# Issuing the value products of two key tiles together, with four probability buffers, in the full attention stage

## The edit

With `causal` false, `pt` has four slots in place of two. The main list of `halfstep` then has the value products of tiles kt-2 and kt-1 after the second unit of each even kt from 2 on, and those of the last two tiles at the end; before, those of tile kt-1 stood after the second unit of every kt from 1 on. The rest is spread over the list by cost as before, and what is left of it goes in ahead of the last pair, where it went ahead of the last value product. ScalarE waits for the value product of four tiles back before it writes `pt`. The causal stage keeps its order and its two slots.

```diff
+def slots(causal):
+    return 2 if causal else 4
+
+
 def halfstep(causal, j, first, last):
     smax_j = j + 2
+    group = slots(causal) // 2
...
     for kt, hp in units:
         main.append((2, ("unit", kt, hp)))
-        if hp == 1 and kt > 0:
-            main.append((4, ("values_in", kt - 1)))
-
-    main.append((4, ("values_in", key_tiles(causal, j) - 1)))
+        if hp == 1 and kt > 0 and kt % group == 0:
+            main += [(4, ("values_in", kt - group + g)) for g in range(group)]
+
+    tiles = key_tiles(causal, j)
+    final = ("values_in", tiles - group)
+    main += [(4, ("values_in", tiles - group + g)) for g in range(group)]
     cost = lambda x: COST.get(x[1], 0)
-    whole, rest = sum(c for c, _ in main[:-1]), sum(map(cost, ev))
+    whole, rest = sum(c for c, _ in main[:-group]), sum(map(cost, ev))
     left = min(rest, LEFT * COST["smax"])
     order, spent, at_main = [], 0, 0
     for c, x in main:
-        now = rest if x == main[-1][1] else (rest - left) * at_main / whole
-        while ev and (spent < now or x == main[-1][1]):
+        now = rest if x == final else (rest - left) * at_main / whole
+        while ev and (spent < now or x == final):
             spent += cost(ev[0])
             order.append(ev.pop(0))
         order.append(x)
         at_main += c
...
-        pt = sb("pt", [P, 2, QH, HALF])
+        pt = sb("pt", [P, slots(causal), QH, HALF])
...
-                                                  v[:, j // 2, kt, h, :], pt[:, kt % 2, h, lo:HALF],
+                                                  v[:, j // 2, kt, h, :], pt[:, kt % slots(causal), h, lo:HALF],
...
-                            if not (isinstance(m, int) and m < 2):
-                                act.wait_ge(S["pv_done"], m - 1)
+                            if not (isinstance(m, int) and m < slots(causal)):
+                                act.wait_ge(S["pv_done"], m + 1 - slots(causal))
                         lo = first_col(j, kt)
-                        nc.scalar.activation(pt[:, kt % 2, 2 * hp:2 * hp + 2, lo:HALF], ps_s[:, hp, :, lo:HALF],
+                        nc.scalar.activation(pt[:, kt % slots(causal), 2 * hp:2 * hp + 2, lo:HALF], ps_s[:, hp, :, lo:HALF],
                                              ACT.Exp).then_inc(S["exp_done"], 1)
```

## The computation

```python
B, L, D, H, HD = 8, 1024, 256, 16, 16
x = x + attn_a(layernorm(x))           # causal, head gates, output projection
x = x + ffn(layernorm(x))              # top 512 of 1024 tokens of a batch element
x = x + attn_b(layernorm(x))           # full attention, the stage changed
x = x + ffn(layernorm(x))

def attn_b(e):
    q, k, v = split(e @ w_qkv)                               # (B, H, L, HD) each
    scores = einsum('bnqd,bnkd->bnqk', q, k) / sqrt(256)
    probs = softmax(scores, axis=-1)
    return einsum('bnqk,bnkd->bnqd', probs, v)               # heads joined
```

## Baseline

| | |
|---|---|
| time, median of 3 runs | 4513.04 us (4510.37 to 4516.92) |
| span of the profiled execution | 4510.4 us |
| TensorE matmul busy | 3818.2 us (85%) |
| VectorE busy | 3099.4 us (69%) |
| ScalarE busy | 2104.7 us (47%) |
| GpSimd busy | 831.5 us (18%) |
| value products of the full attention (L826, `b_ps_c`) | 4096 instructions, 545.9 us busy |
| score units (L809, `b_ps_s`) | 2048 instructions, 612.6 us busy |
| products for the maxima (L751, `b_ps_m`) | 2048 instructions, 703.1 us busy |
| maxima on VectorE (L901, `b_part_max`) | 2048 instructions, 1284.2 us busy, 230.0 us idle before them |
| exp on ScalarE (L847, `b_pt`) | 1024 instructions, 990.4 us busy, 510.5 us idle before them |

### Profiler output for the unedited kernel

One profiled execution on the slowest core, in us unless ns is written; L12 is line 12 of the kernel. 1 busy time (PEld: TensorE's weight loads), 2 busy tenths in 40 slices (PEclk: granted clock), 3 DMA queues, 4 the chain that ended last, 5 costly groups with the idle time before them and its releaser, 6 DMA issues. The chain is left out here.

```text
span 4510.4 us, 76203 instructions
## 1 busy us (share of the span) xinstructions
PE 3818.2 (85%) x22040; PEld 1756.6 (39%) x22040; DVE 3099.4 (69%) x7130; ACT 2104.7 (47%) x2661; POOL 831.5 (18%) x775
## 2 busy tenths in 40 slices
PE   2389889889888899679638999999999999998597
PEld 1144444444444444346422333333333333332364
DVE  5366656666666666667347888788788888885773
ACT  3044434444444444444223666566566566667442
POOL 2211111111111111046310111111111111110454
PEclk6599999999999999889857999999999999999798
DMA  4433333333333333023234333333333333330134
GB/s 147 83 56 57 60 60 68 64 59 57 60 60 63 56 56 56 20 71 97 70 99 63 60 59 60 55 58 56 57 56 56 57 56 56 56 56 20 56 117 126
DMA packets 204831, 293.07 MB, mean 65 GB/s; under 512 B 38948, under 2 KB 148392, under 8 KB 198312
## 3 DMA queue, kind: packets, MB, share of 16 engines
q1 hardware_dynamic: 192168, 254.75, 29.7%
q0 software_dynamic: 12288, 33.57, 2.6%
HBM read 185.97 MB, written 100.67 MB: 64 GB/s over the span
## 5 line engine op out<-in xcount | busy, mean ns | idle before, releaser
L901 DVE TENSOR_REDUCE b_part_max<-b_ps_m 128x1 f32<-128x512 f32 x2048 | 1284.2, 681 | 230.0 <-PE b_ps_m L751 222.5
L847 ACT ACTIVATE b_pt<-b_ps_s 128x1024 f32<-128x1024 f32 x1024 | 990.4, 1023 | 510.5 <-PE b_ps_s L809 510.0
L901 DVE TENSOR_REDUCE a_part_max<-a_ps_m 128x1 f32<-128x512 f32 (+3 forms) x1536 | 767.4, 548 | 236.4 <-PE a_ps_m L751 130.3
L847 ACT ACTIVATE a_pt<-a_ps_s 128x1024 f32<-128x1024 f32 (+3 forms) x768 | 601.4, 808 | 607.8 <-PE a_ps_s L812 375.0
L751 PE MATMUL b_ps_m<-b_kst,b_qst 96*128 96x512 bf16 x2048 | 703.1, 392 | 58.2 <-DVE b_part_max L901 33.1
L809 PE MATMUL b_ps_s<-b_qst,b_kst 99*128 99x512 bf16 x2048 | 612.6, 383 | 28.2 <-ACT b_pt L847 11.7
L826 PE MATMUL b_ps_c<-b_pt,b_v 128*32 128x512 f32 x4096 | 545.9, 605 | 1.0 <-ACT b_pt L847 1.0
L751 PE MATMUL a_ps_m<-a_kst,a_qst 96*128 96x512 bf16 (+3 forms) x1536 | 480.6, 346 | 60.4 <-DMA a_kst<-a_k_scratch 23.8
L809 PE MATMUL a_ps_s<-a_qst,a_kst 99*128 99x512 bf16 (+3 forms) x1536 | 434.5, 346 | 86.1 <-DMA a_qst<-a_mparts 60.2
L751 PEld LDWEIGHTS b_ps_m<-b_kst,b_qst 96*128 96x128 bf16 x2048 | 170.7, 97 | 668.8 <-DVE b_part_max L901 447.1
L826 PE MATMUL a_ps_c<-a_pt,a_v 128*32 128x512 f32 (+3 forms) x3072 | 328.7, 500 | 0.0
(11 more groups left out here) (181 smaller groups left out, 4424.7 us busy)
## 6 DMA issues: line engine op xcount, KB each, us to landing
a_qst<-a_q_scratch SPq DMA_DIRECT2D x192, 128.0 KB, 5.6
a_kst<-a_k_scratch SPq DMA_DIRECT2D x192, 128.0 KB, 5.9
b_qst<-b_q_scratch SPq DMA_DIRECT2D x192, 128.0 KB, 5.7
b_kst<-b_k_scratch SPq DMA_DIRECT2D x192, 128.0 KB, 6.0
ht_scratch<-n_hts SPq DMA_DIRECT2D x16, 1024.0 KB, 3.9
a_ht<-ht_scratch SPq DMA_DIRECT2D x16, 1024.0 KB, 4.9
b_ht<-ht_scratch SPq DMA_DIRECT2D x16, 1024.0 KB, 4.9
a_q_scratch<-a_parts SPq DMA_DIRECT2D x96, 128.0 KB, 2.4
```

What stands on the lines that cost most here:

```text
L847: nc.scalar.activation(pt[:, kt % 2, 2 * hp:2 * hp + 2, lo:HALF], ps_s[:, hp, :, lo:HALF], ACT.Exp).then_inc(S["exp_done"], 1)
L901: nc.vector.tensor_reduce(part_max[:, js % 2, h, i, c:c + 1], o[:, 0:keys], AX_X, ALU.max).then_inc(done, 1)
```

## A guess before measuring

The prediction took TensorE to bound the full attention stage, with VectorE close behind; 51 us of waits for exp minus 16 us saved gave +35 us, stated as 4546 us, with a range of 4500 to 4588 us.

## Timing with the edit

The edit cost 1.8% of the run time.

The changed kernel takes 4596.11 us (median of 4 runs, 4593.62 to 4602.0) beside 4513.15 us before: slower by 83 us, a ratio of 1.0183 with a 95% interval of 1.0169 to 1.0197. The forecast was 4546 us, slower, within 4500 to 4588: the direction came, the size was more than double the 33 us forecast.

What follows compares the result with a forecast made beforehand.

Steps and rivals of the forecast that it cites:

- the six units at the head: At the head of a half-step, six units in a row replace waits for exp already there, so nothing was added.
- TensorE sets the pace: In the full attention stage TensorE is busy for 124.35 of 128 us, VectorE for 107.98 and ScalarE for 79.03.
- no matmul is saved: The change takes no matmul away; it was only to save switches into and out of value products, some 0.1 us each.
- the two value products of a pair don't become neighbours: Within a half-step, two or three smax items fall between a pair's two products; only the last pair stays adjacent.
- the adjacent pair saves 0.25 us: The last pair of each half-step saves at most 0.25 us, 16 us over 64 half-steps.
- a run of four units waits about 0.7 us for exp: With two score halves, the third unit starts at 1.76 us instead of 1.3, the fourth at 2.73 instead of 2.41.
- projections and bank waits soften both runs: Two runs of four in a half-step, softened by projections and waits for banks: 0.8 us for both, 51 us in all.
- The sum itself: Over the full attention stage, 51 us of added waits minus 16 us saved by adjacent pairs gives +35 us.

## Review

### Why the direction was right and the size wrong

The main cause: with four units (six at the head of a half-step) and no value product between them, units wait until exp has freed one of the two score halves, and TensorE, which paces the full attention stage, stands still. With exp shortened to half of its columns in both kernels, the distance between changed and former order fell from 83 us to 8 us (4507.6 against 4499.7 us); that edit added nothing else but a fill of `pt` of 3.5 to 6.9 us ahead of each attention. In the half-steps j = 2 and j = 3, which have neither projections nor products for v, it fell from 60 us to 9 us. With VectorE's maxima taken over half of the keys instead it stayed at 81 us (4542.7 against 4461.6 us). With four buffers and the old order the kernel took 4514.7 us, as before.

The step that failed is a term put at nothing: that the six units at the head of a half-step only take over waits for exp that are there already. The head waited 0.25 to 0.3 us longer in every kind of half-step, some 19 us of the 48 us by which the forecast fell short. The other terms fell short by less, all to the same side.

The prediction step by step:

- That TensorE sets the pace, and that no matmul is saved: right. The counts and durations are the same, and ScalarE and VectorE only idle longer, until TensorE.
- That the two value products of a pair don't become neighbours, since the order deals other items by cost: right. In a half-step j = 2 two smax products stand between the second pair; only the last pair is adjacent.
- That the adjacent pair saves 0.25 us, 16 us over the stage: only where the second product has not to wait. In a half-step j = 1 the pair occupies TensorE for 1.86 us (3055.41 to 3057.27), where two single ones take 1.00 each and 0.1 for the second entry, so about 0.24 saved. In j = 2 it takes 2.02, since its second half waits for the last exp: 0.1 saved. That makes about 10 us in place of 16. These are its rows in j = 2 and, below, what follows it:

```profile
3081.09 0.16 PEld L833 LDWEIGHTS b_ps_c<-b_pt,b_v 128*32 128x32 f32 x8 [0.23 <-issue]
3082.11 0.16 PEld L833 LDWEIGHTS b_ps_c<-b_pt,b_v 128*32 128x32 f32 x8 [0.86 <-ACT b_pt L854]
3083.11 0.11 PEld L816 LDWEIGHTS b_ps_s<-b_qst,b_kst 99*128 99x128 bf16 x2 [0.84 <-issue]
```

- That a run of four units waits about 0.7 us for exp: right in mechanism and size. The first run of a j = 2 half-step waits 0.50 + 0.27 = 0.77 us, the second 0.18 + 0.26 = 0.44 us.
- That projections and bank waits soften both runs to 0.8 us in a half-step, 51 us in all: nearly right as a mean, though no half-step looks like it. The two runs cost 1.2 us in j = 2 and j = 3, 0.9 in j = 0 and 0.4 in j = 1, about 59 us over the stage.
- That the six units at the head add nothing: wrong, the largest miss. The head of j = 2 waited 0.54 us for exp before and 0.80 us after.

```profile
3059.08 0.11 PEld L816 LDWEIGHTS b_ps_s<-b_qst,b_kst 99*128 99x128 bf16 x2 [0.61 <-ACT b_pt L854]
3059.99 0.11 PEld L816 LDWEIGHTS b_ps_s<-b_qst,b_kst 99*128 99x128 bf16 x2 [0.58 <-ACT b_pt L854]
3061.83 0.11 PEld L816 LDWEIGHTS b_ps_s<-b_qst,b_kst 99*128 99x128 bf16 x2 [0.59 <-ACT b_pt L854]
```

The starts are 0.91 us apart from the third unit on, the pace of exp; the context transposes cover one of them, and the sixth waits again. Before, a value product came after the fourth unit, so there was no sixth to wait.

- Left out of the sum: waits for a bank. In j = 2 they come to 0.59 us against 0.18 before, most of it one smax after the first pair that waits 0.41 us, since VectorE is at the shift item just then. In j = 0 they became 0.4 us shorter, so that over the stage they add only some 3 us.
- The sum itself: 51 - 16 = +35 us on 4513 us gives 4548 us, where 4546 us was stated. This changes nothing.

The ledger of a half-step j = 2, from the starts of TensorE's instructions, as the time that a start lies behind where the streaming before it ends:

| | before | after | prediction of the difference |
|---|---|---|---|
| exp, head of the half-step | 0.54 | 0.80 | 0 |
| exp, two runs of four | 0 | 1.21 | +0.8 |
| exp, value products | 0.05 | 0.15 | 0 |
| banks of the ring | 0.18 | 0.59 | 0 |
| last pair adjacent | | -0.25, before the wait above | -0.25 |
| sum of the difference | | +1.73 | +0.55 |
| measured | | +1.86 | |

The 0.1 us that are left over lie within what the reading of single starts can resolve.

The same for all kinds of half-steps, in us, before and then after; here a start is late by what it lies beyond the shortest distance seen between two instructions of the same kinds, which makes the figures some hundredths larger (medians):

| starts late at | j = 0 | j = 1 | j = 2 and j = 3 |
|---|---|---|---|
| units of the head | 0.29, 0.58 | 0.55, 0.84 | 0.55, 0.84 |
| later units (the two runs of four) | 0.04, 0.90 | 0.06, 0.46 | 0.04, 1.24 |
| items of the ring | 3.05, 2.64 | 0.88, 0.78 | 0.28, 0.66 |

So of the 48 us that the forecast of 35 us lacks, about 19 are the head, 8 the runs, 6 the pair and 3 the banks; the rest is 4 us outside the stretch between the first and the last copy of `ps_c`, and single half-steps that differ from the median.

Two pages of the Trainium skill bear on this. "ScalarE: Activation LUTs", section What ACT_TABLE_LOAD costs, gives an ACTIVATE with immediate scale and bias 186 ns + 0.833 ns per element, with 93 ns of overlap back to back; for 1024 elements that is an estimate of 1.04 us alone and 0.95 in a row. The traces agree: 1.02 us for one alone, and 3.77 us for four. "TensorEngine Tiling (Array Packing)", section Key Properties, says that a change of tiling mode drains TensorE. The trace agrees in that the change costs time: the 128x32 value products start 0.31 us after the last smax of a series whose members are 0.22 us apart. Of the 0.24 us that an adjacent pair saves, 0.1 us is this entry.

What stays open: with exp shortened, TensorE's granted clock fell to 1.2 GHz more often (eleven stretches of 3.4 us within the stage in the former order, eight in the changed one, four in the kernel before), and why isn't known. The 8 us between the two kernels with the short exp are a distance of medians (ten runs and four); in the profiled executions the changed one was even 2 us shorter (4506.1 against 4508.2 us), and the stage is equal only as a sum, as the former order lost time to the clock in j = 1. And no order was tried that shortens the head alone, so its 19 us are read from starts of the trace and not from a run. With single value products two tiles behind, and so no runs of four, the kernel took 4561.8 us, 46 more than before: the head's waits stayed, and waits for banks grew by 38 us over the stage.

### What to carry to other kernels

When an order is regrouped, count what now stands between two instructions that share a ring: the longest run of producers, the depth of their own ring, and the consumer's pace give the wait, and deeper buffers one stage further on (here `pt`) don't help it. Price every run of producers, also one at a place where waits stand already: two more units at the head cost 19 us here, where nothing had been put down. And a wait taken away can return at another ring: without the runs of four 60 us of waits for exp went, and 35 us of waits for banks came. An item that a cost walk deals out will also land inside a group that was meant to stay together.

### What was not expected of the hardware

Taking 261 ns off each of the 2048 maxima (681 to 420 ns) made both kernels about 53 us faster (4461.6 us for the one before), although TensorE was busy for 124.35 of 128 us in the middle of the stage. In the kernel before, 16 of the 53 us lie ahead of the first half-step, where 64 maxima follow on each other (38.36 us, then 22.13 us). The other 37 us lie between the first and the last copy of `ps_c` (1706.7 us, then 1669.4 us). Over this stretch TensorE's busy time fell from 1649.28 to 1627.75 us, for the same 9018 matmuls. So 21.5 of the 37 us had been waits that counted as busy time: a smax alone is recorded with 0.38 us where those in a series start 0.22 us apart, and a wait between two that is shorter than the difference doesn't show. The weight loads, idle for 425.0 us before smax products until a bank was read, showed the place, though by far more than its size.
